# First item's x split moved to GpSimd, and the expert choices moved later, in a LoRA and mixture-of-experts kernel

**Profile.** One profiled execution on the slowest core, in us unless ns is written; L12 is line 12 of the kernel. 1 busy time (PEld: TensorE's weight loads), 2 busy tenths in 40 slices (PEclk: granted clock), 3 DMA queues, 4 the chain that ended last, 5 costly groups with the idle time before them and its releaser, 6 DMA issues.

```text
span 418.3 us, 9046 instructions
## 1 busy us (share of the span) xinstructions
PE 413.8 (99%) x3625; PEld 411.7 (98%) x3625; DVE 281.7 (67%) x365; ACT 230.1 (55%) x305; POOL 4.0 (1%) x8
## 2 busy tenths in 40 slices
PE   8999999999999999999999999999999999999997
PEld 6999999999999999999999999999999999999997
DVE  6998688767678747755558856766656666655653
ACT  7766547565467436554555645555554545555441
POOL 3000000000000000000000000000000000000000
PEclk9999999999999999999999999999999999999999
DMA  7856134645564242432545333352423543242001
GB/s 242 310 165 230 38 155 189 234 147 188 202 195 156 80 152 75 152 128 101 202 152 195 101 110 100 98 183 103 144 93 148 192 152 119 109 146 82 2 0 52
DMA packets 13510, 58.79 MB, mean 141 GB/s; under 512 B 1440, under 2 KB 2208, under 8 KB 13472
## 3 DMA queue, kind: packets, MB, share of 16 engines
q1 hardware_dynamic: 13472, 58.24, 40.5%
HBM read 56.14 MB, written 2.10 MB: 139 GB/s over the span
## 4 chain that ended last, share of the span: by engine, by line
PE 98%; DVE 1%; DMA 1%; ACT 0%; issue 0%; SPq 0%
PE up_ps L629 10%; PE gate_ps L629 10%; PE up_ps L630 10%; PE gate_ps L630 10%; PE gate_ps L631 10%; PE up_ps L631 10%; PE out_ps L629 9%; PE out_ps L631 9%; PE out_ps L630 9%; PE l_ps L630 2%; PE l_ps L631 2%; PE l_ps L629 2%; PE up_ps L813 1%; PE gate_ps L813 1%; PE l_ps L683 1%; PE gate_ps L746 1%
## 5 line engine op out<-in xcount | busy, mean ns | idle before, releaser
L463 DVE TENSOR_TENSOR w_lo<-w_raw,w_hi 128x1536 fp32r<-128x1536 f32 (+1 forms) x65 | 112.4, 1729 | 6.8 <-ACT w_hi L356 6.8
L363 ACT ACTIVATE gelu<-gate_ps 128x512 f32<-128x512 f32 x96 | 57.1, 594 | 89.0 <-PE gate_ps L631 88.0
L557 DVE SCALAR_TENSOR_TENSOR hid<-gelu,route_w,up_ps 128x512 f32<-128x512 f32 x64 | 47.8, 746 | 72.0 <-PE up_ps L631 37.3
L356 ACT ACTIVATE w_hi<-w_raw 128x1536 fp32r<-128x1536 f32 x63 | 93.5, 1484 | 3.8 <-PE out_ps L631 3.8
L383 ACT ACTIVATE hid_hi<-hid 128x512 fp32r<-128x512 f32 x96 | 60.6, 631 | 62.8 <-DVE hid L554 40.5
L463 DVE TENSOR_TENSOR hid_lo<-hid,hid_hi 128x512 fp32r<-128x512 f32 x96 | 66.0, 687 | 18.7 <-ACT hid_hi L383 18.7
L629 PE MATMUL gate_ps<-x_hi,w_lo 128*128 128x256 f32 x248 | 68.4, 276 | 0.0
L630 PE MATMUL gate_ps<-x_lo,w_hi 128*128 128x256 f32 x248 | 68.4, 276 | 0.0
L631 PE MATMUL gate_ps<-x_hi,w_hi 128*128 128x256 f32 x248 | 68.4, 276 | 0.0
L629 PE MATMUL up_ps<-x_hi,w_lo 128*128 128x256 f32 x248 | 68.4, 276 | 0.0
L630 PE MATMUL up_ps<-x_lo,w_hi 128*128 128x256 f32 x248 | 68.4, 276 | 0.0
(11 more groups left out here) (143 smaller groups left out, 849.7 us busy)
## 6 DMA issues: line engine op xcount, KB each, us to landing
w_raw<-experts SPq DMA_DIRECT2D x63, 768.0 KB, 4.4
s_raw<-shared SPq DMA_DIRECT2D x7, 384.0 KB, 3.2
outT<-y SPq DMA_DIRECT2D x7, 256.0 KB, 2.7
x_in<-x SPq DMA_DIRECT2D x3, 512.0 KB, 5.1
w_raw<-experts SPq DMA_DIRECT2D x2, 384.0 KB, 3.5
x_in<-x SPq DMA_DIRECT2D x2, 256.0 KB, 3.4
w_raw<-shared SPq DMA_DIRECT2D x1, 384.0 KB, 5.5
base<-base_wT SPq DMA_DIRECT2D x1, 256.0 KB, 3.4
```

The source lines that it names most:

```text
L356: nc.scalar.activation(w_hi[:, r % SPLIT, :], w_raw[:, r % RAW, :], ACT.Copy).then_inc(w_hi_done, 1)
L363: nc.scalar.activation(gelu[:, s % 2, :], gate_ps[s % 2][:], ACT.Gelu_apprx_tanh) \
L463: return nc.vector.tensor_tensor(out, value, hi.bitcast(F32), ALU.subtract)
L557: ins = nc.vector.scalar_tensor_tensor(hid[:, s % 2, :], gelu[:, s % 2, :], w, up_ps[s % 2][:], ALU.mult, ALU.mult)
```

**Old kernel.**

| what | value |
|---|---|
| time, median of 3 | 420.19 us (420.17 to 420.25) |
| time of the profiled execution | 420.19 us |
| its span in the profile | 418.3 us |
| busy TensorE, VectorE, ScalarE, GpSimd | 413.8, 281.7, 230.1, 4.0 us |
| ScalarE, high part of half a first quarter (128x768) | 0.83 us |
| ScalarE, gelu of one step (128x512) | 0.60 us |
| GpSimd, x low part of the first, of the second item (128x512) | 1.27, 1.73 us |

**Task.**

```python
# first layer, for each item b
out = jnp.einsum('btc,oc->bto', x, W_base) + b_base
h = jnp.einsum('btc,erc->bter', x, As)
lora = jnp.einsum('bter,eor,be->bto', h, Bs, w)      # w = cond_8
x = x + out + lora * 2.0
# second layer, router_logits = cond_8
rw = softmax(router_logits)
w, sel = jax.lax.top_k(rw, 2)
w = w / w.sum(axis=-1, keepdims=True)
w = w / 12 + (1 - 1 / 12) * w
x = x + sum_over_chosen(w_e * down_e(gelu(gate_e(x)) * up_e(x))) + shared_mlp(x)
```

**Patch.** GpSimd, after the low part of A, waits for the first item's x, copies it into its high part and then makes its low part; it no longer waits for the softmax. The low part of the second item's x waits until both low parts of W0 are made. ScalarE no longer makes the first item's x high part, so the counts on `x_hi_done` fall by one. VectorE chooses for item 0 after the first x1 instead of before W0, and for items 1 to 7 in the third step, where before it chose for items 3 to 7 (items 1 and 2 stood behind the first x1). The matmuls that keep TensorE busy ahead of the first layer are 5 instead of 7.

```diff
-    WARM, WARM_LORA, WARM_X_LO = 15, 7, 3
+    WARM, WARM_LORA, WARM_X_LO = 15, 5, 3
...
             nc.gpsimd.tensor_tensor(a_lo[:], a_raw, a_hi[:].bitcast(F32), ALU.subtract).then_inc(a_lo_done, 1)
-            pool.wait_ge(routing, 5)
+            pool.wait_ge(first_x_loaded[0], 16)
+            nc.gpsimd.tensor_copy(x_hi[:, 0:IC], x_in[:, 0:IC]).then_inc(first_x_hi_done, 1)
             for i in range(ITEMS):
-                pool.wait_ge(x_hi_done, i + 1)
+                if i == 0:
+                    pool.wait_ge(first_x_hi_done, 1)
+                else:
+                    pool.wait_ge(x_hi_done, 1)
+                    pool.wait_ge(w0_lo_done, ITEMS)
                 c = slice(i * IC, (i + 1) * IC)
                 nc.gpsimd.tensor_tensor(x_lo[:, c], x_in[:, c], x_hi[:, c].bitcast(F32), ALU.subtract) \
                   .then_inc(first_x_lo_done, 1)
...
             nc.scalar.activation(table[:, 2:3], table[:, 3:4], ACT.Gelu_apprx_tanh)
-            x_part(0, 0)
             for i in range(ITEMS):
                 w0_part(0, i)
             x_part(0, 1)
...
                     if first and s == 2:
-                        choose(range(3, B))
+                        choose(range(1, B))
                         weigh()
...
             softmax()
-            choose([0])
             dve.wait_ge(base_loaded, 16)
...
             x1_make(0, 0)
-            choose([1, 2])
+            choose([0])
             x1_part(0, 0)
...
                         if n == 0:
                             pe.wait_ge(w0_hi_done, i + 1)
-                            pe.wait_ge(x_hi_done, i + 1)
+                            if i == 0:
+                                pe.wait_ge(first_x_hi_done, 1)
+                            else:
+                                pe.wait_ge(x_hi_done, 1)
```

More of the change, by code:

```diff
@@ L154, in cond_resid_kernel @@
         x_hi_done, x_lo_done = sem("x_hi_done"), sem("x_lo_done")
-        first_x_lo_done = sem("first_x_lo_done")
+        first_x_hi_done, first_x_lo_done = sem("first_x_hi_done"), sem("first_x_lo_done")
         mixed_b_hi_done, mixed_b_lo_done = sem("mixed_b_hi_done"), sem("mixed_b_lo_done")
@@ L465, in x_part @@
             def x_part(it, i):
-                dve.wait_ge(x_hi_done, it * ITEMS + (i + 1))
+                dve.wait_ge(x_hi_done, it * ITEMS + i)
                 c = slice(i * IC, (i + 1) * IC)
@@ L691, in layer0 @@
                 for i in range(ITEMS):
-                    pe.wait_ge(x_hi_done, it * ITEMS + (i + 1))
+                    pe.wait_ge(x_hi_done, it * ITEMS + i)
                     pe.wait_ge(x_lo_done, (it - 1) * ITEMS + (i + 1))
```

**Outcome.** The kernel now needs 0.99% more time.

The changed kernel took 424.63 us (median of 4 runs, 423.67 to 438.52) against 420.18 us before; the ratio is 1.0099, with a 95% interval of 1.0068 to 1.0130. It is slower by about 1%.

What follows compares the result with a forecast made beforehand. TensorE was taken as bound by latency, then gapless from about 11 us. A 0.45 us gain in front, about 0.5 us lost at the halves and a late third-step product together gave about +0.8 us: 421.0 us, range 419.9 to 421.6.

Steps and rivals of the forecast that it cites:

- The gain in front: First layer on TensorE: starts about 0.4 us earlier, with 0.45 us gained up to the first experts' step.
- The first expert's two halves: Load issued near 11.2, halves arrive near 14.4 and 15.2, VectorE's first product ends near 17.3; about 0.5 us lost.
- The second quarter: Load of the first expert's second quarter: lands later, near 17; no TensorE wait put down for it.
- The third step's choices: Two more VectorE choices, about 0.4 us; the third step's product starts near 25.2, with around 1 us to spare before.
- The way to the other side: Halves land within about 2.5 us, 0.45 us stay gained: 419.75 us; chance of over 0.2% faster 0.06.

**Why the prediction was right or wrong.**

The prediction was 421.0 us (419.9 to 421.6); 424.63 us was measured. The direction was right, the size was not.

**The main cause of the outcome.** The late first choice delays the expert loads by 3.9 us, and the load of the second quarter of the first expert then lands at 20.15 us, 7.96 us after its issue. ScalarE works in program order, so the high part of the first product stands behind that quarter's conversion, and TensorE waits 2.91 us in front of its first down matmuls. With the first choice alone put back ahead of W0, that wait was gone, the down matmuls started 2.91 us earlier, and the kernel took 421.18 and 421.79 us. With the choices alone moved in the kernel before, the wait was there too, and the two times were 427.42 and 427.10 us (mean clock 0.996).

**The gain in front: right.** The first layer was to start 0.4 us earlier and about 0.45 us was to be gained up to the experts' step. It started 0.34 us earlier (7.20 instead of 7.54), and the second item's low-part pass 0.50 us earlier (9.97 instead of 10.47).

**The first expert's two halves: right.** The load was forecast for 11.2, the halves for 14.4 and 15.2 (11.2 plus the 3.5 us used is 14.7 for the first), the end of the first product for 17.3, with the gain gone and about 0.5 us lost. The load was issued at 11.12, ScalarE took up the halves at 14.25 and 15.25, the product ended at 17.31, and the up matmuls started at 17.36 instead of 16.83, 0.53 us late.

**The second quarter: the step that failed.** It was to land near 17, and no wait of TensorE was put down for it. It landed at 20.15: 12 of the 16 DMA engines were done by 17.09, three more by 18.71, the last at 20.15, and a load has landed only with its last engine. The margin could have been counted: conversion, high part, low part and issue take 1.48 + 0.53 + 0.70 + 0.14, with two gaps of 0.02 us some 2.9 us, and TensorE was ready at 20.14 (23.05 minus 2.91), so every landing after about 17.2 is paid in full; 20.15 minus 17.2 gives the wait of 2.9 us. The estimate sat at the edge of that margin. It was too short as well: in the kernel before this load took 6.5 us, which is also the median of the three loads of its size in the first 24 us. From 12.19 that is 18.7, and thus an estimate of 1.5 us of waiting. I had put in under 5 us. The other 1.4 us is the longer landing, 7.96 instead of 6.52 us. Before, the load had been issued at 8.29 and was there when ScalarE came to it at 15.82, so up to 7.5 us cost nothing; after, ScalarE was free for it at 16.6, 4.4 us after its issue.

**The third step's choices: right in length, wrong as a cost.** They were to take about 0.4 us, and the third step's product, late beyond its spare time of about 1 us, was to make the loss of 0.8 us. With the first choice put back ahead of W0, that product was 0.4 us later than the shift of its front, and no wait of TensorE followed. In the changed kernel the product started at 28.18 and not near 25.2, because the stretch ahead of it had been pushed back; there too TensorE has no wait for it. The 25.2 was not added up from its terms: 23.42, with 1.2 us for the later conversion of the second quarter (17.0 instead of 15.82) and 0.4 us for the choices, is 25.0.

**The clock: not foreseen.** In the profiled execution the granted clock fell to the lower level in the stretch after the 2.91 us wait, which made 1.7 us. Two executions without that fall took 423.67 and 423.76 us. The range would have been missed without the clock too.

**The way to the other side.** The halves were to land within about 2.5 us and keep the gain. They took about 3.1 and 3.6 us from issue. With the first choice put back and GpSimd's part kept, the kernel was not faster than before either (421.18 and 421.79 us against 420.18): GpSimd's work on x then ran beside VectorE's softmax, and the first layer started at 8.51 instead of 7.54.

**What to carry to other kernels.**

Before moving what triggers a load, count the margin of every load behind it, not just of the first: the time from issue to need, less the landing time that loads of that size show in the same stretch (here 6.5 us as the median) and not in the whole run (4.4 us, the median of all 63 such loads of the kernel before). In an engine that works in order, a late conversion also holds up all that stands behind it, here the high part of a product that was ready at 17.31 and was taken up at 21.57. And a transfer lands with its slowest DMA engine: here 12 of 16 were done 3.1 us before the last, so bytes over mean bandwidth is too short an estimate.

**What the runs showed of the hardware.**

- A 768 KB load behind two of 384 KB on an idle queue took 7.96 us to land in one trace, and 7.38 us in one with nothing issued behind it. In the latter one of 16 DMA engines was at work from 17.5 to 19.0 us, at 25 GB/s, then none, and the load landed at 19.50.
- The last of the 16 engines to report a load of 768 KB came 1.44 us (changed kernel), 1.41 us (nothing issued behind it) and 1.20 us (kernel before) after the fifteenth.
- Beside GpSimd's low part of x (a tensor operation of two inputs), a VectorE operation of the softmax with two inputs in SBUF took 0.83 us instead of 0.22. The Trainium skill, "GPSIMD Engine Reference", section "Key points", says that the two engines share their SBUF interfaces and contend where a VectorE instruction has two SBUF inputs; the traces agree, and with GpSimd held back the 0.22 us returned.
- Whether they collide differed from trace to trace: where x was there earlier and GpSimd's copy of it started at 4.61, its work met the softmax; with starts at 4.72 and 4.96 the softmax operation took 0.22 us.
- After a wait of 2.91 us TensorE's clock fell to its lower level (0.58 and 0.57 of full speed on average in two stretches of 2 us), while two other executions of the same kernel had a mean clock of 1.000. After a wait of 2.30 us, with the choices alone moved in the kernel before, it was at 0.50 from 25 to 28 us; after one of 2.33 us, in the changed kernel with the loads behind the second quarter held back, it stayed at 1.00. So the length of this wait alone does not tell whether the clock falls.
